# Four transposes of the identity ahead of each of TensorE's last groups of matmuls, in a fused graph and attention kernel

**Profiler page.** How to read it: one execution, slowest core, us unless ns; L and a number is a source line. 1 busy time by engine, 2 the same in 40 slices (tenths; PEclk the granted TensorE clock), 3 DMA queues, 4 the chain that set the end, 5 groups by cost and what they waited for, 6 DMA issues and landing times.

```text
span 1405.3 us, 28322 instructions
## 1 busy us (share of the span) xinstructions
PE 1350.6 (96%) x8832; PEld 1142.9 (81%) x8832; DVE 905.7 (64%) x2477; ACT 903.1 (64%) x2191; POOL 410.5 (29%) x390
## 2 busy tenths in 40 slices
PE   5879999999999999999999999999999999999886
PEld 4668888888888888888888888888888888888664
DVE  3545866667686666768666676866667686666743
ACT  3446767577676757767675776767577675757653
POOL 1223224223322422332242234224323422432200
PEclk9999999999999999999999999999999999999965
DMA  4012132221212222121222212132221213222000
GB/s 135 20 36 67 38 83 53 63 61 32 72 44 82 52 62 59 31 72 45 82 52 59 60 32 71 47 82 52 55 63 31 73 47 82 52 54 64 18 16 16
DMA packets 66850, 77.82 MB, mean 55 GB/s; under 512 B 14336, under 2 KB 43776, under 8 KB 66816
## 3 DMA queue, kind: packets, MB, share of 16 engines
q1 hardware_dynamic: 66816, 77.39, 20.5%
HBM read 21.77 MB, written 8.39 MB: 21 GB/s over the span
## 4 chain that ended last, share of the span: by engine, by line
PE 89%; issue 2%; DVE 1%; ACT 1%; POOLq 0%; POOL 0%; DVEq 0%; ACTq 0%
PE gate_bank L363 54%; PE turn_bank L516 8%; PE score_bank L363 6%; PE mix_bank L532 4%; PE score_bank L498 4%; PE turn_bank L363 3%; PE mix_bank L363 3%; PE gate_bank L433 3%; PE score_bank L451 1%; PE turn_bank L546 1%; PE score_bank L502 1%; ACT stage L664 0%; DVE stage L855 0%; DVE stats L801 0%; DVE v_sb L845 0%
## 5 line engine op out<-in xcount | busy, mean ns | idle before, releaser
L934 POOL TENSOR_TENSOR rhT_lo<-rhT,rhT_hi 128x512 fp32r<-128x512 f32 x96 | 122.7, 1292 | 699.5 <-ACT rhT_hi L579 699.2
L664 ACT ACTIVATE stage<-stage,neg_max 128x256 f32<-128x256 f32 x512 | 254.3, 500 | 72.5 <-DVE neg_max L855 72.5
L855 DVE CUSTOM_DVE_ANT_0 stage<-score_bank,mask 128x256 f32<-128x256 f32 x512 | 194.8, 421 | 101.3 <-PE score_bank L498 51.5
L363 PE MATMUL gate_bank<-aT_hi,w_hi 128*128 128x512 f32 x576 | 234.3, 407 | 9.1 <-ACT aT_hi L579 6.4
L363 PE MATMUL gate_bank<-aT_hi,w_lo 128*128 128x512 f32 x576 | 228.4, 397 | 0.0
L579 ACT ACTIVATE probsT<-turn_bank 128x512 f32<-128x512 f32 x256 | 152.3, 595 | 44.2 <-PE turn_bank L516 38.2
L363 PE MATMUL gate_bank<-aT_lo,w_hi 128*128 128x512 f32 x576 | 179.1, 396 | 0.0
L516 PE MATMUL turn_bank<-ident,stage 128*128 128x128 f32 x1024 | 167.7, 282 | 4.6 <-ACT probsT L579 4.6
L516 PEld LDWEIGHTS turn_bank<-ident,stage 128*128 128x128 f32 x1024 | 124.6, 144 | 32.5 <-issue 11.3
L363 PEld LDWEIGHTS gate_bank<-aT_hi,w_hi 128*128 128x128 f32 x576 | 108.9, 189 | 33.0 <-ACT aT_hi L579 7.2
L770 DVE SCALAR_TENSOR_TENSOR move<-z_tanh,gate_bank 128x512 f32<-128x512 f32 x96 | 65.9, 687 | 104.4 <-ACT gate_bank L629 104.3
(11 more groups left out here) (132 smaller groups left out, 3201.0 us busy)
## 6 DMA issues: line engine op xcount, KB each, us to landing
k_stack<-kT_hi SPq DMA_DIRECT2D x240, 64.0 KB, 2.0
q_stack<-qT_hi SPq DMA_DIRECT2D x240, 64.0 KB, 2.0
xT_in<-xT SPq DMA_DIRECT2D x34, 256.0 KB, 3.1
x_in<-x SPq DMA_DIRECT2D x34, 256.0 KB, 3.7
out<-y SPq DMA_DIRECT2D x32, 256.0 KB, 2.2
k_stack<-kT_lo SPq DMA_DIRECT2D x120, 64.0 KB, 2.0
q_stack<-qT_lo SPq DMA_DIRECT2D x120, 64.0 KB, 2.0
stage<-w4T SPq DMA_DIRECT2D x1, 512.0 KB, 6.5
```

The source lines that it names most:

```text
L363: last = nc.tensor.matmul(psum, left_at(left[l], c), right_at(right[r], c), start=(start and n == 0), stop=(stop and n == wanted[-1]), ski ...
L664: nc.scalar.activation(probs[:, h % 2, n, :], neg_scores[:, h % 2, n, :], ACT.Exp, scale=-1.0, bias=neg_max[b][:, h, n:n + 1], accum_out=s ...
L855: nc.vector.tensor_tensor_reduce(out=neg_scores[:, h % 2, n, :], in0=score_bank[h % 2][:, n * N:(n + 1) * N], in1=mask[:, n, :], scale=1.0 ...
L934: nc.gpsimd.tensor_tensor(rhT_lo[:, c, :], rhT[:, c, :], rhT_hi[:, c, :].bitcast(f32), ALU.subtract).then_inc(rh_lo_made, 1)
```

**Old kernel.**

- time, median of 3 runs: 1407.71 us (1407.33 to 1408.01)
- the profiled execution's own time: 1407.06 us
- its span: 1405.3 us
- TensorE matmuls, busy: 1350.6 us (96%), 8832 instructions
- TensorE weight loads, busy: 1142.9 us (81%)
- VectorE, busy: 905.7 us (64%)
- ScalarE, busy: 903.1 us (64%)
- GpSimd, busy: 410.5 us (29%)
- mean granted TensorE clock: 0.978 of full

**Reference program.**

```python
h = x
for _ in range(3):
    a = einsum('nm,bmd->bnd', adj, h)
    av = concatenate([a, a], axis=-1)
    z = sigmoid(lin(av, w3, b3) + lin(h, u3, ub3))
    r = sigmoid(lin(av, w4, b4) + lin(h, u3, ub3))
    hv = tanh(lin(av, w5, b5) + lin(r * h, u5, ub5))
    h = (1 - z) * h + z * hv
x = layernorm(x + h)
q, k, v = x @ Wq + bq, x @ Wk + bk, x @ Wv + bv        # 8 heads of 32
s = q k^T / sqrt(32) + (1 - adj) * -1e9
x = layernorm(x + softmax(s) v @ Wo + bo)
```

**Patch.** From the moment the last pair's last gate group (`t`, step 2, chunk 1) is issued, TensorE does four transposes of the 128x128 float32 identity into columns 0 to 127 of gate bank 0 ahead of each group. No gate group is left then, and nobody reads that bank again. 61 groups of iteration 16 and 16 of iteration 17 are preceded by them, 77 in all, which makes 308 transposes. The four stand ahead of the group's own waits. The other engines are not touched.

```diff
+            FILL = 4
+
+            def fill():
+                for _ in range(FILL):
+                    nc.tensor.matmul(gate_bank[0][:, 0:P], ident[:], ident[:],
+                                     is_transpose=True, start=True, stop=True)
+
             def body(pairs):
+                filling = pairs[0] is None and pairs[1] is None
                 for name, a, b, lag in plan:
-                    if pairs[lag] is not None:
-                        (gated if name in GATED else attention)(name, a, b, pairs[lag])
+                    if pairs[lag] is None:
+                        continue
+                    if filling:
+                        fill()
+                    (gated if name in GATED else attention)(name, a, b, pairs[lag])
+                    filling = filling or (pairs[0] is None and (name, a, b) == ("t", STEPS - 1, C - 1))
```

**After the run.** Change in run time: +0.83%.

The changed kernel takes 1418.57 us (median of 4 runs, 1418.25 to 1418.99) beside 1407.86 us before (1407.33 to 1410.31): a ratio of 1.0083, with a 95% interval of 1.0061 to 1.0104. It is slower by 10.7 us. The profiled execution took 1418.25 us, its span is 1416.5 us, and the mean granted TensorE clock is 0.994 where it was 0.978.

The account below looks back on a forecast made before the run. TensorE was taken to bound the heads, mostly at half clock before; with the clock held, +1.5, +3, 0, -3.3 and +0.5 us sum to +1.7, plus 2 for a half-clock spell: 1411.5 us, range 1402 to 1432.

Parts of the forecast that it names:

- TensorE's own time on the scores: Both last batches' heads: scores priced within own work of 14.5 and 10.5 us, from 12 matmuls of 256 columns taking 1.43 us.
- The clock is held: After the last gates, from about 1318 us: extra work keeps TensorE busy enough for 2.4 GHz most of the time.
- a spell at half clock: Behind the wait from 1359 to 1365 us: fills cost over 1 us each, likeliest 2 us, 10 or more if it lasts.
- The price of a fill at full clock: Throughout the tail: each fill takes 0.45 us, so 77 fills add 35 us.
- The count: Fills in the heads: 30 in the first batch's, adding 13.5 us, and 27 of 0.45 us in the second's.
- First stretch, from the last gate group to the first scores: Up to 1334.18 us: most fills hide in waits, some three do not, +1.5 us.
- First batch's heads: About 1334.2 to 1359.1 us: 14.5 us own work plus 13.5 of fills make 28 against 24.9, +3 us.
- Second batch's heads: 1365.1 to about 1391 us: 10.5 us own work and 27 fills make 22.7 against 26, -3.3 us.
- The end: After the second batch's heads, from about 1391 us: adds 0.5 us.
- Its way to a faster kernel: Clock holds throughout and waits inside the heads swallow a quarter of the fills, some 8 us: 1402 us; faster 0.2.
- a fixed cost per interruption: Follow-up rival B, between tail groups: interrupting their order costs; half the stops save at least 5 us; no chance given.

**Why the prediction was right in direction and too small in size.**

The main cause of the slowdown: 308 transposes on a path that TensorE already bounds cost some 25 to 32 us with the clock held, and the clock that they hold gives back only some 14 to 21. Measured is the difference, 10.7 us, and that eight per group in place of four cost 28.2 us more at an equal clock.

In what follows a fill is the four transposes ahead of one group of matmuls. Each of the last two batches has eight heads; a head's scores are its six matmuls on 32 rows, a turning transposes its probabilities in two halves, and a mix multiplies them by the values `v_sb`. A spread transposes the inverse sums of the softmax, and `x1` is the turning of the next batch's layer norm, from which its `q`, `k` and `v` are made. The tail, from the last gate group to the end, took 87.35 us before and 98.11 after.

The prediction had the direction and, in the main, the mechanism, and forecast +3.8 us. The term most mis-sized is TensorE's own time on the scores: 2.7 us too low in each of the two batches, 5.4 us in all.

- **The clock is held: right.** The prediction expected the extra work to keep TensorE at 2.4 GHz most of the time, with a spell at half clock behind the waits of 1359 to 1365 us, priced at 2 us. Measured: mean granted clock 0.994 against 0.978. Before, the clock fell at about 1337.6 us, after 20 us in which TensorE was busy 68% and then 75% (halves of 10 us) and no wait was longer than 1.5 us. It came back at about 1354.6, behind windows of 5 us that were 86 to 100% busy, and fell again at about 1365, behind one that was 38% busy. After the change the one spell was at 1379 to 1383 us, as expected behind that wait: the window 1380 to 1385 has 0.73, and six scores, two fills, half a turning and a mix of four matmuls took 4.2 us there in place of 2.6.
  The Trainium skill, in "TensorE: Matmul & The Clock Gate", Part 4, says that the full clock doesn't engage for transpose-mode matmuls, as these don't count as busy in the same way; by that the added transposes would hold nothing. This case's runs go against it, at least for transposes among ordinary matmuls: with one per group the clock was 0.978, with four 0.994, with eight 0.993. The measurement decides.
- **The price of a fill at full clock: right.** It was put at 0.45 us for four; it was 0.44. With twice as many the kernel took 1446.8 us, 28.2 us more at the same clock, 0.092 us per transpose. So five parts in six of the added transposes' time is on the path, and few of them hide. The count was off: behind the scores of the first head stand 28 fills in the first batch's stretch and 25 in the second's, where the prediction has 30 and 27, so that each stretch was priced 1.2 us too high by this.
- **First stretch, from the last gate group to the first scores, put at +1.5 us: +4.45 measured.** It was argued that all but three fills hide in waits. But ten of them, that of `x1` itself among them, stand ahead of `x1` in the last heads of the pair before, where a turning, a fill and the other half of the turning follow one another and ScalarE waits for the second half. The chain passes from there through the probabilities and the spread, and `x1` came 3.7 us later, 0.4 of them from a later start. Then TensorE was late enough for the waits for `v_sb` and for the row maxima (0.6 and 1.1 us) to vanish, so that the fills ahead of the first scores were not hidden either.
- **First batch's heads, put at +3: +5.5 measured.** TensorE's own work was priced too low: the six 32-row scores of a head were taken as six matmuls of the product's pace, some 0.7 us. Alone between other groups they take 0.90 us and 0.15 us more before the next matmul. Eight heads at 0.34 us more are 2.7 us. Two fills fewer than counted take 1.2 us off; the 1 us that is left was not split further.
- **Second batch's heads, put at -3.3, and +2 for a spell at half clock: +2.2 measured.** Predicted were 22.7 us and the spell, 24.7 in all, measured 27.75; the miss against the forecast change is 3.5 us, the largest of any stretch. Again the scores (2.7 us) and four waits of 0.25 us for turned probabilities, less two fills fewer (1.2 us); the spell at half clock cost 1.6 us where 2 were put. Some 1 us is open here too.
- **The end, put at +0.5: -1.6 measured.** At full clock the spread, the mix and the output product run faster than before (the mix of 16 matmuls 1.0 us, at half clock 1.9), and most of their fills hide in the waits for ScalarE.
- **A term the prediction didn't have: overlapping scores.** With nothing between them, the scores of two neighbouring heads, which use different groups of 32 rows, overlap: 12 matmuls in 1.25 us at full clock. With four transposes between, the two heads take 2.39 us (1339.00 to 1341.39), of which 0.44 are the transposes: 0.70 us lost per pair, some 3.5 us for the five pairs of the tail. This is in part the same 2.7 us per batch as above, seen from the kernel before, and is not added to them. At half clock the loss is larger, 1.2 us for a pair, and this with the half-clock price of a transpose (0.21 us) is the likely reason why a single one per group already made 1418.2 us at a clock of 0.978.
  "TensorEngine Tiling (Array Packing)", Key Properties, in the Trainium skill, says that tiles operate independently and that changing the tiling mode drains the engine. The trace agrees with both: overlapping scores, and 0.15 us more on leaving them for a full transpose, as also behind the mix of 128 rows and 32 columns (0.59 us for a fill, 0.44 elsewhere).

What the clock gives back can be told in three ways, and they differ. The kernel before took 1403.0 to 1403.9 us in the executions at a clock of 0.982 or 0.983 and 1407.0 to 1410.5 at 0.975 to 0.978, on a line 0.91 us for 0.001; carried on to 0.994 this makes 14.6 us for the 0.016, an estimate outside the clocks at which it ran. The kernel with two per group took 1419.5 and 1420.0 us at 0.982 and 1405.8 at 0.994, 14.0 us for 0.012, which makes 18.6 us for 0.016. And four per group and one per group take the same time (1418.6 and 1418.2 us), so that 231 transposes, 21 us at 0.092 each, are paid for by 0.016 of clock.

What the fills cost is then 10.7 us more than the gain: 25 us, or 0.082 us per transpose, by the first way, which is also what lies between two and four per group at a clock of 0.994 (12.8 us for 154). The price from four to eight, 28.2 us, and the 3.5 us for the overlaps make 31.7, an upper end, as the first transposes find more waits to hide in. With the gain of 18.6 us this sum gives 13.1 us beside 10.7 measured. The split between price and gain is no closer than that; the net, and that most of the transposes' time lies on the path, are measured.

The measured time lies within the stated range, and the slowdown in the forecast direction, but of its 10.7 us the prediction had only 3.8. Its way to a faster kernel, waits within the heads that swallow a quarter of the fills, did not come: TensorE had 1.5 us of waits for turned probabilities left. That a fixed cost per interruption is the main price falls: eight ahead of every second group, half the stops and 304 transposes, took 1422.9 us, with a tail of 99.2 us against 98.1.

**What to carry to other kernels.**

Work that only keeps a clock up is best put where its engine waits anyway. Ahead of each group of the engine that bounds the stretch it costs nearly its full time, and here that was more than the clock gave back: fills in all 77 places +10.7 us, in the 52 within the heads +12.3 (with a tail 9.9 us longer), in the 25 outside them +/-0, with the clock falling again in the heads. Even those 25, most of them in waits, took 3.8 us of their 10.9 at an equal clock. Before putting anything between two groups, look whether they overlap in the timeline: where a row of the second starts within 0.01 us of a row of the first, a single transpose between them ends that.

**What the runs showed of the hardware.**

- Transposes in float32 among ordinary matmuls held TensorE's clock: a mean of 0.994 with 308 of them in the tail, 0.978 with 77 or none. Whether ordinary matmuls in their place would do the same was not run.
- The clock fell to half though TensorE never waited longer than 1.5 us in the 20 us before, at 68 and 75% busy; with one transpose per group, at 75 and 85% in the 20 us before, it fell 0.9 us later, counted from the last gate group.
- The granted clock near the fall is not the same in each execution of one program: seven executions of the kernel with two per group had 0.982 to 0.994 and differed by 14 us, while four of the kernel with four had 0.994 each and differed by 0.7 us.
- Scores of 32 rows in neighbouring row groups overlap: two heads in 1.25 us at full clock and 2.18 at half, against 1.05 us for one head alone at full clock, the change to a full transpose included.
